# A macaron transformer block on eight cores: nine dummy matmuls between the transposes of the last tiles

## The chip, the cores and the metric

The kernel runs on all 8 cores of one Trainium2 chip, two dies of four cores each. Every core works on its own sequence of 512 tokens by 128 features and shares nothing with the others. The metric is device time in microseconds of the slowest core, smaller is better.

## The reference

For each of the 8 sequences (512 x 128, fp32):

```python
def spectral(x):                     # twice, before and after the block
    real = x @ cos(theta + theta_noise); imag = x @ sin(phi + phi_noise)
    return sqrt(real * real + imag * imag)

x = x + 0.5 * spectral(layernorm(x))
y = layernorm(x)
h = y + attention(layernorm(y) * g1 + b1)      # 16 heads of 8, rope, causal window of 128 back
z = layernorm(h) * g2 + b2
x = x + h + (silu(z @ w1) * (z @ w3)) @ w2     # hidden 352, padded to 384 in the kernel
x = x + 0.5 * spectral(layernorm(x))
```

## The kernel before, in words

The 512 tokens are four tiles of 128. The first part (spectral step, norms, projections) goes in three units of 1, 1 and 2 tiles; attention goes in five groups of three or four blocks of 32 queries; everything behind attention goes tile by tile, tiles 0 to 3. Each engine has its order written out by hand, and the engines meet at semaphores; no planner moves anything. So an instruction that has no wait of its own on TensorE runs as soon as the ones ahead of it on TensorE are through, and what stands behind it waits for it.

`keep_warm(n, bank)` (L875 to L879) issues n dummy matmuls: the bf16 identity as weights, the same identity four times over as the 512 moving columns, into a PSUM bank that nobody reads afterwards. The kernel before calls it near its start only, 17 dummies in all (their matmul has the line L878 in the profile).

The change lies in the tail, where tile 0 is already done up to its last spectral step and tiles 1 to 3 leave attention together. TensorE's order there is `weigh(9)` (the last weighted sum of values, L1015), `project_out(1)`, `attn_T(2)`, `weighedT(3)`, `project_out(2)`, `attn_T(3)`, `normed2T(1)`, `project_out(3)`, `hidden(1)`, `normed2T(2)`, `hidden_gate(1)`, and so on. What these do for a tile:

- `weighedT` (L1025) turns the attention output so that tokens are rows; VectorE's `normalise` (L722, L725) divides by the softmax sum and writes attn.
- `attn_T` (transpose, L883) turns attn; ScalarE copies it to attnT; `project_out` (L1047) multiplies by wo; VectorE's `residual` (L731) makes h and `h_stats` (L628, L632) its mean and variance.
- ScalarE's `h_ln` and `h_exp` make the reciprocal deviation. n2 is the normed h: for tile 1 on GpSimd (L295), for tiles 2 and 3 on VectorE (L739). The trace names it n.
- `normed2T` (transpose, L883) turns n2, ScalarE copies it to n2T with the gain and the bias, `hidden` (L1056) and `hidden_gate` (L1061) are the two projections to 384 features, `project_down` (L1067) the one back. `turned_x2` (L883) and `spectral_2` (L1077) are the last spectral step.

ScalarE's order in the same stretch is o_copy(3), attn_T(2), h_ln(1), h_exp(1), attn_T(3), h_ln(2), h_exp(2), normed2T(1), h_ln(3), h_exp(3), normed2T(2), sigmoid steps of tile 1. VectorE's is residual(1), h_stats(1), normalise(3), residual(2), h_stats(2), norm2(2), residual(3), h_stats(3), clamp_up(1). All ScalarE activations have one line, L336. The output bank `OUT_BANK` holds the weighted sums of attention; `weighedT(3)` waits until ScalarE has copied the last of them out, so the bank is free behind it.

Of the kernel before, what the change touches and what calls it, by code (L numbers as in the profile page):

```python
# [58 lines left out]
def build(nc, x, angles, qkv, tables, late, out):  # L59
    ctx = ExitStack()  # L60
    with ctx:
# [71 lines left out]
        S0, S1, S2, S3, OUT_BANK, TURN_BANK, X, Y = (ps[:, i, :] for i in range(8))  # L133
# [68 lines left out]
        def tile_cols(t):  # L202
            return slice(t * P, (t + 1) * P)
# [669 lines left out]
        def _(pe):  # L873
            mm = nc.tensor.matmul

            def keep_warm(n, bank):
                for _ in range(n):
                    mm(bank.rearrange("p (b n) -> p b n", b=4), ident_b[:, :], ident_b[:].unsqueeze(1).to_broadcast([P, 4, P]),  # L878
                       start=True, stop=True)  # L879

            def transposes(bank, src, lo, hi, done):
                for t in range(lo, hi):
                    ins = nc.tensor.transpose(bank[:, (t - lo) * P:(t - lo + 1) * P], src[:, t, :], ident[:, :])  # L883
                ins.then_inc(done, 1)
# [134 lines left out]
            def weighedT(t):  # L1019
                pe.wait_ge(o_out, t + 1)  # L1020
                if t > 0:
                    pe.wait_ge(attn_done, t)
                pick = ident[:].rearrange("p (b c) -> p b c", b=2)[:, :, 0:VC]
                for a in range(2):
                    ins = mm(TURN_BANK[:, 2 * VC * a:2 * VC * (a + 1)], o_sb[:, t, a, :], pick, start=True, stop=True)  # L1025
                ins.then_inc(oT_mm, 1)

            def attn_T(t):
                pe.wait_ge(attn_done, t + 1)
                if t == 0:  # L1030
                    pe.wait_ge(rot_out[1], 3)
                if t == 1:
                    pe.wait_ge(xT_out[1], 1)
                if t == 2:
                    pe.wait_ge(exp_done, QUADS * (NG - 1) + 2)
                if t == 3:
                    pe.wait_ge(exp_done, QUADS * NG)
                transposes(ATTN_BANK[t], attn, t, t + 1, attnT_mm)

            def project_out(t):  # L1040
                pe.wait_ge(attnT_out, t + 1)
                if t == 0:
                    pe.wait_ge(late_in, 16)
                    pe.wait_ge(vbd_ready, 8)
                if t == 1:
                    pe.wait_ge(sq_out[1], 1)
                mm(WO_BANK[t][:, 0:P], attnT[:, tile_cols(t)], wo, start=True, stop=True).then_inc(wo_mm, 1)  # L1047

            def normed2T(t):
                pe.wait_ge(*((n2_pool, t + 1) if t < POOL_NORMS else (n2_dve, t + 1 - POOL_NORMS)))  # L1050
                transposes(N2_BANK[t], n2, t, t + 1, n2T_mm)

            def hidden(t):
                pe.wait_ge(n2T_out, t + 1)
                for c in range(CHUNKS):
                    ins = mm(UP_BANK[t][:, c * P:(c + 1) * P], w1[:, c * P:(c + 1) * P], n2T[:, tile_cols(t)], start=True, stop=True)  # L1056
                ins.then_inc(up_mm, 1)
# [115 lines left out]
            project_out(1)  # L1173
            attn_T(2)
            weighedT(3)
            project_out(2)
            attn_T(3)
            normed2T(1)
            project_out(3)
            hidden(1)  # L1180
            normed2T(2)
            hidden_gate(1)
# [63 lines left out]
```

## Time and profile before

| | us |
|---|---|
| three runs | 69.40, 69.38, 68.79 (median 69.38) |
| the profiled execution | 69.92 |
| span of its slowest core (6), first to last instruction | 68.0 |
| spans of the other cores | 66.0 to 67.1 |
| busy on the slowest core: TensorE, VectorE, ScalarE, GpSimd | 58.2, 49.0, 46.7, 17.9 |

The profiled execution lies 1.9 us above the span of its slowest core: what is around the instructions. PE is TensorE's matmuls, PEld its weight loads, DVE VectorE, ACT ScalarE, POOL GpSimd. An fp32 matmul shows as two matmul records. The ends of matmul records are modelled and hold the time until the result has drained, so records of successive matmuls overlap: the step from start to start is what one costs in a stream.

### The profile page before, as it was taken

The numbers are of one execution on the slowest core, as the hardware profiler recorded it, in microseconds if no ns is written. First come the engines' busy times: TensorE is split into PE (matmuls) and PEld (weight loads), VectorE is DVE, ScalarE is ACT, GpSimd is POOL, SyncE is SP. The second block draws the span as 40 slices with busy tenths as digits, with TensorE's granted clock in tenths as the row PEclk, the third lists the DMA queues.
The fourth block names the chain that finished last, engine by engine and source line by source line (L and its number), as shares of the span: only waits on it lengthen the run. The fifth ranks groups of instructions, "written<-read, shape, count | busy, mean of one in ns | idle before, by whom it ended". The sixth has DMA issues, their size and how long they took to land.

```text
span 68.0 us, 1878 instructions; the slowest of 8 cores (66.0 to 68.0 us)
## 1 busy us (share of the span) xinstructions
PE 58.2 (85%) x729; PEld 43.5 (64%) x729; DVE 49.0 (72%) x132; ACT 46.7 (69%) x136; POOL 17.9 (26%) x38
## 2 busy tenths in 40 slices
PE   0869979798999999999999999999975999999400
PEld 0316537274876787886789788899743999866100
DVE  1219514489899998999999997999496356784540
ACT  0702999969489999966720991499347498998850
POOL 5601602631698440000340005002046105002000
PEclk9999999999999999999999999999999559999995
DMA  0784089100000000000000000000100000000111
GB/s 0 148 220 155 2 275 338 78 0 0 10 10 0 0 10 0 0 10 0 0 0 0 10 0 0 0 0 10 39 0 0 0 0 0 0 10 0 39 39 39
DMA packets 1720, 2.45 MB, mean 36 GB/s; under 512 B 176, under 2 KB 1200, under 8 KB 1712
## 3 DMA queue, kind: packets, MB, share of 16 engines
q1 hardware_dynamic: 1424, 1.70, 8.0%
q10 hardware_dynamic: 288, 0.63, 3.7%
q8 instruction: 6, 0.10, 0.6%
q14 instruction: 2, 0.02, 0.1%
HBM read 2.07 MB, written 0.26 MB: 34 GB/s over the span
## 4 chain that ended last, share of the span: by engine, by line
PE 56%; ACT 16%; DVE 14%; DMA 6%; issue 3%; POOL 1%; DVEq 0%
PE ps L1015 12%; PE ps L1056 6%; PE ps L981 6%; DMA xt<-x 6%; PE ps L992 6%; PE ps L928 5%; ACT mag L336 4%; PE ps L1061 4%; PE ps L1067 4%; PE ps L883 3%; DVE prob_T L717 3%; ACT ln_var L336 3%; DVE nmax L707 2%; PE ps L960 2%; PE ps L1025 2%
## 5 line engine op out<-in xcount | busy, mean ns | idle before, releaser
L336 ACT ACTIVATE prob<-ps 128x480 f32<-128x480 f32 (+1 forms) x20 | 10.5, 578 | 5.8 <-PE ps L992 5.8
L707 DVE TENSOR_REDUCE nmax<-ps 128x3 fp32r<-128x480 f32 (+1 forms) x20 | 12.0, 654 | 0.8 <-PE ps L981 0.6
L717 DVE STREAM_TRANSPOSE prob_T<-prob 128x480 f32<-128x480 f32 (+1 forms) x20 | 12.3, 657 | 0.2
L1015 PE MATMUL ps<-prob_T,v_heads 128*36 128x96 f32 (+3 forms) x256 | 9.7, 227 | 0.1
L1015 PEld LDWEIGHTS ps<-prob_T,v_heads 128*36 128x36 f32 x256 | 8.8, 113 | 1.2 <-issue 0.5
L878 PE MATMUL ps<-ident_b 128*128 128x512 bf16 x17 | 6.7, 513 | 1.9 <-POOL ident_b L244 1.9
L992 PE MATMUL ps<-nmax,ident_r 128*128 128x480 f32 (+1 forms) x20 | 7.4, 432 | 0.1
L336 ACT ACTIVATE ln_var<-mv,const_col 128x1 f32<-128x1 f32 (+1 forms) x17 | 4.6, 289 | 2.4 <-DVE mv L632 2.3
L981 PE MATMUL ps<-rope,q_heads 32*128 32x160 f32 (+4 forms) x128 | 5.6, 304 | 0.0
L981 PEld LDWEIGHTS ps<-rope,q_heads 32*128 32x128 f32 x128 | 4.4, 185 | 0.9 <-ACT q_heads L336 0.3
L1056 PE MATMUL ps<-n2T,late_sb 128*128 128x128 f32 x24 | 4.6, 342 | 0.3 <-ACT n2T L336 0.3
L300 POOL TENSOR_TENSOR hxy<-h,x 128x128 f32<-128x128 f32 x4 | 1.8, 456 | 11.5 <-DVE h L731 11.5
L928 PE MATMUL ps<-n1T,qkv_sb 128*128 128x128 f32 (+1 forms) x24 | 4.5, 324 | 0.2 <-ACT n1T L336 0.2
L305 POOL TENSOR_TENSOR gated<-weighted,sig 128x384 f32<-128x384 f32 x2 | 2.0, 1002 | 10.0 <-ACT sig L336 10.0
L1056 PEld LDWEIGHTS ps<-n2T,late_sb 128*128 128x128 f32 x24 | 3.9, 244 | 0.6 <-ACT n2T L336 0.5
L878 PEld LDWEIGHTS ps<-ident_b 128*128 128x128 bf16 x17 | 2.1, 128 | 3.5 <-POOL ident_b L244 1.9
L992 PEld LDWEIGHTS ps<-nmax,ident_r 128*128 128x128 f32 x20 | 3.5, 189 | 0.9 <-DVE nmax L707 0.4
L1061 PE MATMUL ps<-n2T,late_sb 128*128 128x128 f32 x24 | 4.0, 313 | 0.0
L290 POOL TENSOR_SCALAR y<-x,mv,rstd 128x128 f32<-128x128 f32 x4 | 3.2, 796 | 3.2 <-ACT rstd L336 3.2
L336 ACT ACTIVATE q_heads<-rope,qkv_sb 128x128 f32<-128x128 f32 (+1 forms) x11 | 4.0, 450 | 0.0
L928 PEld LDWEIGHTS ps<-n1T,qkv_sb 128*128 128x128 f32 x24 | 3.3, 190 | 0.8 <-ACT n1T L336 0.6
L1067 PE MATMUL ps<-late_sb,gated 128*128 128x128 f32 x24 | 3.6, 288 | 0.2
(100 smaller groups left out, 115.5 us busy)
## 6 DMA issues: line engine op xcount, KB each, us to landing
late_sb<-late SPq DMA_DIRECT2D x1, 640.0 KB, 5.9
cos_sin<-tables SPq DMA_DIRECT2D x1, 512.0 KB, 4.7
qkv_sb<-qkv ACTq DMA_DIRECT2D x1, 358.0 KB, 5.3
raw<-angles ACTq DMA_DIRECT2D x1, 256.0 KB, 4.3
out<-x SPq DMA_DIRECT2D x4, 64.0 KB, 1.5
xt<-x SPq DMA_DIRECT2D x2, 64.0 KB, 4.3
xt<-x SPq DMA_DIRECT2D x1, 128.0 KB, 5.2
```

What stands on the lines that cost most here:

```text
L290: g.tensor_scalar(y[:, t], x1[:, t], mv[:, 1, t, 0:1], rstd[:, 1, t:t + 1], ALU.subtract, ALU.mult).then_inc(y_ready, 1)
L336: return nc.scalar.activation(*a, **k)
L707: v.tensor_reduce(nmax[:, g, i, 0:n], SCORE_BANK[i][:, 0:n * cs].rearrange("p (j c) -> p j c", c=cs), AX, ALU.max, negate=True).then_inc(m ...
L717: v.transpose(dst, src).then_inc(turned, 1)
L878: mm(bank.rearrange("p (b n) -> p b n", b=4), ident_b[:, :], ident_b[:].unsqueeze(1).to_broadcast([P, 4, P]), start=True, stop=True)
L928: ins = mm(PROJ_BANK[k][i][:, at + m * n:at + (m + 1) * n], weights, n1T[:, cols(k)], start=True, stop=True)
L981: ins = mm(SCORE_BANK[i][:, (m + 1) * cs - keys:(m + 1) * cs], q_heads[part, j].rearrange("p c n -> p (c n)"), rope[part, 1, low:low + key ...
L992: mm(SCORE_BANK[i][:, 0:n * cs].rearrange("p (j c) -> p j c", c=cs), ident_r[:, :], nmax[:, g, i, 0:n].unsqueeze(2).to_broadcast([P, n, cs ...
L1015: ins = mm(dst, v_heads[:, j, 2 * a + b, :], turned_blocks(2 * a + b, col, high - low), start=(j == first), stop=True, skip_group_check=True)
L1056: ins = mm(UP_BANK[t][:, c * P:(c + 1) * P], w1[:, c * P:(c + 1) * P], n2T[:, tile_cols(t)], start=True, stop=True)
L1061: ins = mm(GATE_BANK[t][:, c * P:(c + 1) * P], w3[:, c * P:(c + 1) * P], n2T[:, tile_cols(t)], start=True, stop=True)
L1067: ins = mm(DOWN_BANK[t][:, 0:P], gated[:, t, c * P:(c + 1) * P], w2[:, c * P:(c + 1) * P], start=(c == 0), stop=(c == CHUNKS - 1))
```

## The change

Nine dummy matmuls in four places of TensorE's order, into the output bank. No wait is added or removed, and no other engine's order is touched.

```diff
             project_out(1)
             attn_T(2)
             weighedT(3)
+            keep_warm(1, OUT_BANK)
             project_out(2)
+            keep_warm(3, OUT_BANK)
             attn_T(3)
+            keep_warm(3, OUT_BANK)
             normed2T(1)
             project_out(3)
+            keep_warm(2, OUT_BANK)
             hidden(1)
             normed2T(2)
             hidden_gate(1)
```

## Rows read from the trace of the kernel before

**Rows 1.** Spans and mean granted clock by core: core 0, 1, 5 and 6.

```profile
core 0: 67.1 us, clock 0.960
core 1: 66.3 us, clock 1.000
core 5: 66.7 us, clock 1.000
core 6: 68.0 us, clock 0.961
```

**Rows 2.** The page, granted clock in 40 slices of 1.7 us, core 6.

```profile
PEclk9999999999999999999999999999999559999995
```

**Rows 3.** Busy by window, core 6: window, length, engines' busy, clock, DMA share, GB/s.

```profile
50.00:51.00 1.00, 0.55 (x3) 0.17 (x2) 0.93 (x5) 0.50 (x3) 0.32 (x2) 1.00 0.00 0
51.00:52.00 1.00, 0.45 (x3) 0.36 (x3) 0.37 (x3) 0.85 (x4) 0.92 (x2) 1.00 0.00 0
52.00:53.00 1.00, 0.68 (x4) 0.57 (x4) 0.93 (x4) 0.38 (x1) 0.46 (x1) 0.77 0.00 0
53.00:54.00 1.00, 1.00 (x7) 1.00 (x6) 0.01 (x1) 0.50 (x2) 0.00 (x0) 0.50 0.00 0
...
56.00:57.00 1.00, 1.00 (x11) 1.00 (x10) 0.60 (x2) 0.76 (x2) 0.51 (x1) 1.00 0.00 0
```

**Rows 4.** The same view of core 0, one window.

```profile
51.00:52.00 1.00, 0.68 (x5) 0.49 (x4) 0.88 (x4) 0.48 (x2) 0.37 (x2) 0.77 0.00 0
```

**Rows 5.** The same view of core 1, two windows.

```profile
50.00:51.00 1.00, 0.41 (x4) 0.33 (x3) 0.40 (x2) 0.77 (x3) 1.00 (x2) 1.00 0.00 0
...
52.00:53.00 1.00, 1.00 (x12) 1.00 (x10) 0.61 (x3) 0.81 (x3) 0.12 (x1) 1.00 0.00 0
```

**Rows 6.** The chain that ended last, core 1: start, length, what.

```profile
51.55 0.95 PE ps L1056 x6
```

**Rows 7.** Timeline of TensorE, core 1, its last matmuls: start, length, instruction.

```profile
61.61 0.70 PE L1077 MATMUL ps<-spec_c,xT 128*128 128x256 f32 x2 [0.37 <-ACT xT L336]
```

**Rows 8.** Timeline of TensorE, core 6: hidden(1) and the last matmuls.

```profile
52.43 1.56 PE L1056 MATMUL ps<-n2T,late_sb 128*128 128x128 f32 x6 [0.33 <-ACT n2T L336]
...
63.35 0.70 PE L1077 MATMUL ps<-spec_c,xT 128*128 128x256 f32 x2 [0.37 <-ACT xT L336]
```

**Rows 9.** Timeline of TensorE, core 6, the dummies at its start.

```profile
1.92 2.31 PE L878 MATMUL ps<-ident_b 128*128 128x512 bf16 x5 [1.92 <-POOL ident_b L244]
...
8.25 0.38 PE L878 MATMUL ps<-ident_b 128*128 128x512 bf16 x1
...
14.53 1.24 PE L878 MATMUL ps<-ident_b 128*128 128x512 bf16 x5
```

**Rows 10.** Timeline of all engines, core 6, where the nine go in.

```profile
49.00 0.27 PE L883 MATMUL ps<-ident,attn 128*128 128x128 f32 x1
...
49.79 0.43 PE L1047 MATMUL ps<-late_sb,attnT 128*128 128x128 f32 x2
...
50.28 0.29 DVE L725 TENSOR_TENSOR attn<-ps,rden 128x128 f32<-128x128 f32 x1
...
50.49 0.28 DVE L731 TENSOR_TENSOR h<-ps,y 128x128 f32<-128x128 f32 x1
50.63 0.33 PE L883 MATMUL ps<-ident,attn 128*128 128x128 f32 x1 [0.41 <-DVE attn L725]
50.70 0.80 POOL L295 TENSOR_SCALAR n<-h,mv,rstd 128x128 f32<-128x128 f32 x1 [0.68 <-ACT rstd L336]
...
50.99 0.28 ACT L336 ACTIVATE attnT<-ps 128x128 f32<-128x128 f32 x1 [0.40 <-PE ps L883]
...
51.35 0.29 ACT L336 ACTIVATE ln_var<-mv,const_col 128x1 f32<-128x1 f32 x1
...
51.55 0.33 PE L883 MATMUL ps<-ident,n 128*128 128x128 f32 x1 [0.60 <-POOL n L295]
...
51.92 0.46 ACT L336 ACTIVATE n2T<-ps,qkv_sb 128x128 f32<-128x128 f32 x1
```

## The prediction, made before the kernel was built

> **What bounds the kernel now.** I read the cores first [rows 1]. Seven spans lie between 66.0 and 67.1 us, core 6 has 68.0, and it sets the time. Its mean granted clock is 0.961 and core 0's is 0.960, while cores 1 and 5 have 1.000. So the reader looks for the place where core 6 lost its clock. The page's clock line [rows 2] shows two slices at half, at about 52.7 to 56 us, and the full clock from the first slice to there; the last slice is at half too, where TensorE has nothing left to do. The busy times by window [rows 3] put the fall into 52 to 53 us and the rise before 56: 2.4 GHz, then 1.2 GHz, then 2.4 again. Before the fall TensorE was busy 0.55, 0.45 and 0.68 of a us, after it all the time. Core 0 shows the same fall a us earlier [rows 4], also right behind its thin stretch. Core 1 has a stretch just as thin (0.41 of a us) and keeps the full clock [rows 5]. So the thin stretch goes with the fall but does not force it; two of eight cores were hit.
>
> What does the fall cost? hidden(1) starts at 51.55 on core 1 and at 52.43 on core 6, the last matmul at 61.61 and 63.35 [rows 6 to 8]. That is 10.06 us at the full clock against 10.92 with the fall: **0.86 us**. The rest of core 6's lateness, 0.88 us at hidden(1), was there before the tail, and the change does not touch it. Without the fall core 6 would have a span of 67.2 us and would still be the last.
>
> The thin stretch itself [rows 10] is a ladder between engines, and TensorE is a small part of it: VectorE writes h and its statistics, ScalarE the deviation, GpSimd n2 of tile 1 (start 50.70, 0.80 us), TensorE turns it at 51.55, ScalarE copies from 51.92, hidden(1) starts at 52.43. TensorE waits 0.41, 0.60 and 0.33 us in it [rows 8, 10], 1.34 us in all, and that is where the dummies go.
>
> **The change, part by part.** Nothing is removed and no wait is added: the cost is TensorE's own order, and what stands behind it. *Price of one dummy.* Five in a row take 1.24 us where one alone takes 0.38 [rows 9], so the step at 2.4 GHz is (1.24 - 0.38) / 4 = 0.215 us. Five took 2.31 us at 1.2 GHz, 1.07 more, so there one costs about 0.215 + 1.07 / 5 = 0.43 us. Nine cost 1.94 us at the full clock.
>
> Now I walk along core 6 [rows 10].
>
> - *One ahead of project_out(2).* TensorE is not idle there, so project_out(2) slides from 49.79 to 50.00 and its result from 50.22 to 50.43. VectorE is busy with attn until 50.57 before it can take it for h. Cost nothing; without that cover it would be 0.215 us on h of tile 2.
> - *Three ahead of attn_T(3).* project_out(2) has streamed at about 50.25; three steps of 0.215 end at 50.90. Attn is ready at 50.57 and its transpose ran at 50.63: it is now late by 0.27. A transpose that comes right behind other work took 0.27 instead of 0.33 us, as its weights were loaded meanwhile (the one at 49.00), so its result is late by 0.21.
> - *What waits behind it on ScalarE.* The copy to attnT goes from 50.99 to 51.20 and ends at 51.48. h_ln(2) behind it started at 51.35, so it starts at 51.50: 0.06 us of slack between the two are eaten and 0.15 remain. From the start of h_ln(2) to the copy of n2T ScalarE is packed (0.57 us, of which h_ln(2) is 0.29 and h_exp(2) and the gaps are the rest), so the copy of n2T(1) can start at 52.07 instead of 51.92.
> - *Three ahead of normed2T(1).* They run from about 51.00 to 51.65. n2 is ready at 51.50, its transpose ran at 51.55 and is now late by 0.10, its result, again 0.06 shorter, by 0.04. ScalarE is later than that, so these three cost nothing more; if ScalarE were free they would cost 0.04.
> - *Two ahead of hidden(1).* project_out(3) has streamed by about 52.0, the two end at 52.45. n2T is there at 52.53, so they are hidden with 0.1 us to spare. hidden(1) starts at 52.58 instead of 52.43. No DMA is issued in any of this, and SP and GpSimd keep their order.
>
> So the dummies fill nearly all of the 1.34 us of waiting and delay hidden(1) by **0.15 us**. From there the chain goes on through hidden(1) on core 1 [rows 6], so the delay comes through in full. Its bounds: nothing at the lower end (an instruction ahead of others in an in-order queue makes none of them earlier), and 1.94 - 1.34 = 0.60 us at the upper end, if each had to pay for itself beyond the idle time. I take 0.15, since it comes from the steps themselves; its weakest part is that a dummy's weight load stays hidden, as it did in rows 9.
>
> *The clock.* If the filled stretch holds the clock, the fall goes, minus 0.86 us on a core that had it. No row of this trace has a stretch that was thin and then filled, so the two ends are nothing and 0.86; I take 0.86, since both falls stand right behind the thin stretch and none stands in the dense 20 us before it [rows 2].
>
> A rule speaks against this. The Trainium skill (TensorE: Matmul & The Clock Gate, section "Why this matters for your kernels") says that the clock drops mid-kernel after long idle gaps between bursts of matmuls, far longer than the gaps here. By it the falls would have another cause and the dummies would bring nothing, which is the first rival below. The row disagrees with it as far as it goes: the clock fell with no gap over 0.60 us ahead of it.
>
> **The sum.** Profiled execution, 69.92 us: core 6 loses 0.86 and pays 0.15, span 67.3, time 69.2. Core 5 would be at 66.9, core 1 at 66.5. The median of the runs, 69.38, answers to a span of 67.5 with the same 1.9 us around it, so its slowest core was not quite as unlucky. In a new run the slowest core lies between one as late as core 6 (67.3 + 1.9 = 69.2) and one like core 5 (66.9 + 1.9 = 68.8). I forecast **69.0 us**, 0.5% under the median.
>
> **The rivals.**
>
> - *The clock still falls (0.17).* What takes it down is not the waiting, as the rule says, and core 1, with the same gaps and no fall, speaks for that. Then 69.38 + 0.15 = 69.5 us.
> - *The clock holds, but the dummies cost up to 0.60 us (0.10),* because weight loads and the turns between dummy and transpose add up: 69.0 + 0.45 = 69.45 us. For it: no row has a dummy between two fp32 transposes.
> - *Slower (0.09): the clock falls inside the dummies.* Core 0's fall stands a us earlier in its time than core 6's, and nothing pins it behind the thin stretch. If it comes at about 50.4 on core 6's scale, the eight dummies from there cost 0.43 each, 3.44 us, against 1.34 us of waiting: 2.1 us late, 71.3 us or so. It decides as soon as the fall lies before the third dummy ahead of attn_T(3); it needs the dense matmuls before 49 us and the first dummies to count for nothing.
> - *The change does not meet the slowest core (0.04).* Where the slowest core is merely late and not throttled, the fall is not there to remove: 69.38 + 0.15 = 69.5 us.
>
> **How the numbers follow.** The forecast has 0.60. Its own range is 68.5 to 69.4: which core is late changes from run to run (68.79 was measured already), and the delay may be 0 to 0.3. The range 68.5 to 69.8 takes in the first, second and fourth rival and leaves out the slower one and some of the edges. A change of 1%, 0.7 us, is about what a measurement of this kernel can tell from none. Faster by over 1% means under 68.7: 0.27 of the forecast's 0.60 and 0.02 of the second rival, 0.29. Slower by over 1%, over 70.1: the third rival's 0.09 and 0.03 of the first, 0.12. The rest is 0.59.
>
> **What the changed profile would show.** Clock: all eight cores at the full clock from the start of the tail to their last matmul; a half slice at 52 to 56 us on any core refutes the central step. Delay: from the copy into h of tile 1 to hidden(1) 0.15 us more than before; the idle time ahead of L883 and L1056 in the tail gone on TensorE; the copy of attnT of tile 3 0.2 us later against h of tile 1. From hidden(1) to the last matmul 10.06 us on every core. The prediction is wrong if hidden(1) is late by 0.4 us or more, or if a core without a fall is the slowest in the runs of before as often as not.

## The result: 68.53 us after 69.26, 1.3% faster

The median of six runs is 68.53 us (68.34 to 69.91), beside 69.26 us for the kernel before (68.79 to 69.45). The ratio is 0.9873, with a 95% interval of 0.984 to 0.9906. The ratio leaves out slow runs, two of the six here (69.44 and 69.91 us), each with one core more than a us behind the others. The forecast of 69.0 us said 0.5%, and gave a gain of more than 1% a chance of 0.29. The way was right and the time lies in the range, but the gain is more than twice the one forecast.

The profiled execution of the changed kernel took 68.42 us. First its cores (span, mean granted clock):

```profile
core 0: 66.3 us, clock 0.994
core 1: 66.5 us, clock 1.000
...
core 4: 66.6 us, clock 0.981
...
core 6: 66.3 us, clock 0.979
```

All eight lie between 66.2 and 66.6 us, and no clock is near the 0.96 of [rows 1]. The page's clock line, of core 4, against [rows 2]:

```profile
PEclk9999999999999999999999999999999999999975
```

The two slices at half are gone; what is left at the end lies behind the last matmul. That is also how a core comes to a mean of 0.98 without a fall in the tail. Now the timeline of core 0 where the dummies went in (start, length, engine, instruction); these rows answer to [rows 10]:

```profile
48.33 0.29 DVE L731 TENSOR_TENSOR h<-ps,y 128x128 f32<-128x128 f32 x1 [0.81 <-PE ps L1047]
...
48.92 0.38 PE L878 MATMUL ps<-ident_b 128*128 128x512 bf16 x1
...
49.13 0.38 PE L1047 MATMUL ps<-late_sb,attnT 128*128 128x128 f32 x2
...
49.35 0.81 PE L878 MATMUL ps<-ident_b 128*128 128x512 bf16 x3
...
50.00 0.27 PE L883 MATMUL ps<-ident,attn 128*128 128x128 f32 x1
...
50.11 0.81 PE L878 MATMUL ps<-ident_b 128*128 128x512 bf16 x3
...
50.31 0.28 ACT L336 ACTIVATE attnT<-ps 128x128 f32<-128x128 f32 x1 [0.59 <-PE ps L883]
50.48 0.29 ACT L336 ACTIVATE ln_var<-mv,const_col 128x1 f32<-128x1 f32 x1
...
50.76 0.27 PE L883 MATMUL ps<-ident,n 128*128 128x128 f32 x1
...
51.07 0.46 ACT L336 ACTIVATE n2T<-ps,qkv_sb 128x128 f32<-128x128 f32 x1
```

Starts are best read as distances from h of tile 1, whose chain no dummy touches. On core 6 of before it stands here:

```profile
49.20 0.29 DVE L731 TENSOR_TENSOR h<-ps,y 128x128 f32<-128x128 f32 x1 [0.81 <-PE ps L1047]
```

From it to the copy of attnT of tile 3 it was 50.99 - 49.20 = 1.79 us, and 1.79 or 1.80 on the other cores; now it is 50.31 - 48.33 = 1.98. So that copy is late by 0.19, as forecast (0.21). But h_ln(2) starts only 0.17 us behind it, while the copy's own record still runs, and the copy of n2T comes 2.74 us behind h of tile 1 instead of 2.72. hidden(1) and the last matmul, core 0:

```profile
51.58 0.94 PE L1056 MATMUL ps<-n2T,late_sb 128*128 128x128 f32 x6
...
61.65 0.70 PE L1077 MATMUL ps<-spec_c,xT 128*128 128x256 f32 x2 [0.37 <-ACT xT L336]
```

hidden(1) is 3.25 us behind h of tile 1, against 3.23 before: the nine dummies cost **0.02 us**, not 0.15. From there to the last matmul it is 10.06 or 10.07 us on every core. Core 6 of before needed 10.92 [rows 8]. The 0.86 us of the fall are gone in full.

### The profile page after: what moved, and what is told of

It is laid out like the page before. It is cut to its first block, busy times and chain, and to the rows that moved or that the text cites. A ratio compares the mean times of both kernels' runs of the same rounds, so it can differ in the third digit from the quotient of the medians.

```text
span 66.6 us, 1896 instructions; the slowest of 8 cores (66.2 to 66.6 us)
## 1 busy us (share of the span) xinstructions
PE 57.7 (87%) x738; PEld 42.6 (64%) x738; DVE 49.1 (74%) x132; ACT 46.5 (70%) x136; POOL 17.8 (27%) x38
## 4 chain that ended last, share of the span: by engine, by line
PE 59%; ACT 17%; DVE 14%; issue 4%; POOL 1%; POOLq 0%; DVEq 0%
PE ps L1015 12%; PE ps L878 8%; PE ps L981 6%; PE ps L992 6%; PE ps L928 6%; ACT mag L336 4%; PE ps L1067 4%; PE ps L1056 4%; DVE prob_T L717 3%; PE ps L1025 3%; PE ps L883 3%; DVE nmax L707 3%; ACT sig L336 3%; PE ps L960 3%; ACT ln_var L336 2%
## 5 line engine op out<-in xcount | busy, mean ns | idle before, releaser
L878 PE MATMUL ps<-ident_b 128*128 128x512 bf16 x26 | 8.8, 450 | 1.9 <-POOL ident_b L244 1.9
L878 PEld LDWEIGHTS ps<-ident_b 128*128 128x128 bf16 x26 | 3.0, 117 | 3.7 <-POOL ident_b L244 1.9
L1056 PE MATMUL ps<-n2T,late_sb 128*128 128x128 f32 x24 | 3.7, 292 | 0.4 <-ACT n2T L336 0.4
L1056 PEld LDWEIGHTS ps<-n2T,late_sb 128*128 128x128 f32 x24 | 3.0, 190 | 1.1 <-ACT n2T L336 1.0
L336 ACT ACTIVATE v_heads<-ps,qkv_sb 128x256 f32<-128x256 f32 x8 | 3.3, 496 | 0.2
```

What stands on the lines that cost most here:

```text
L336: return nc.scalar.activation(*a, **k)
```

## Experiments

Two theories at first. **A**: filling the thin stretch holds the clock, and that is the whole gain. **C**: the falls have another cause and were missing from one profile by chance. A fall can be counted in every run, since each core's mean clock is recorded: a core that fell in the tail has 0.969 or less, one that did not has 0.979 or more, and nothing lies between; in the profiles every core counted so shows the fall in its windows. In the 52 runs of the kernel before that went beside these experiments, on three chips, 164 of 416 cores fell, 39%; on the chip on which the changed kernel was timed again it was 101 of 248. In 51 runs at least one did, and in 43 a fallen core was the slowest. The median span of a fallen core was 67.3 us, of the others 66.4.

### Nine narrow dummies (narrow9)

```diff
+            def keep_warm_narrow(n, bank):
+                for _ in range(n):
+                    mm(bank[:, 0:BQ], ident_b[:, :], ident_b[:, 0:BQ], start=True, stop=True)
```

called in place of `keep_warm` at the four places.

> The nine dummies stay where they are, but each moves 32 columns instead of 512 (keep_warm_narrow). Theory A (filling the thin stretch holds the clock): the stretch stays nearly as thin as before, so one to three of the eight cores still fall to 1.2 GHz near hidden(1), with 10.92 us from hidden(1) to the last matmul on them and 10.06 on the others; hidden(1) not later than in the kernel before; time as before, 69.1 to 69.4 us. Rival B (instructions in the gaps are enough, however short): no core falls, 68.4 to 68.6 us. Rival C (the falls have nothing to do with this stretch and were absent from the profile after by chance): falls as in A, but then late5 and first4 show them just as often.

Measured: 69.48 us, ratio 1.000 (0.9966 to 1.0035), 15 of 80 cores fell, some core in each of the ten runs. Busy times by window of core 4, which fell (window, length, PE, PEld, DVE, ACT, POOL, clock, DMA share, GB/s):

```profile
50.00:51.00 1.00, 0.47 (x7) 0.37 (x6) 0.44 (x2) 0.73 (x3) 1.00 (x2) 1.00 0.00 0
51.00:52.00 1.00, 0.71 (x7) 0.60 (x6) 0.86 (x4) 0.50 (x2) 0.39 (x2) 0.84 0.00 0
52.00:53.00 1.00, 1.00 (x7) 1.00 (x7) 0.17 (x1) 0.50 (x2) 0.15 (x1) 0.50 0.00 0
```

Seven matmuls stand in the first window instead of three, and the engine is still idle half of it. On that core hidden(1) started at 51.60 and the last matmul at 62.52, 10.92 us. Instructions in the gaps are not enough; rival B falls. They do something, though: 19% of the cores fell, and 38% (40 of 104) in the runs of the kernel before beside them. The time does not show it, as each run kept a fallen core, and in four of the ten the slowest was a late core of another kind (see the last experiment).

### Parts of the nine (late5, first4, late3, late1, one_each)

Each has `keep_warm` with other numbers at the four places: ahead of project_out(2), attn_T(3), normed2T(1) and hidden(1).

```diff
-            1, 3, 3, 2     (the changed kernel)
+            0, 0, 3, 2     late5
+            1, 3, 0, 0     first4
+            0, 0, 3, 0     late3
+            0, 0, 1, 0     late1
+            1, 1, 1, 1     one_each, one_each_again
```

> Only the five dummies behind attn_T(3): 3 ahead of normed2T(1), 2 ahead of hidden(1). Theory A: the two later waits of TensorE (0.60 and 0.33 us of 1.34) are filled, the first (0.41) stays; if that is enough no core falls and the time is 68.4 to 68.6 us, if not a fallen core shows 10.92 us and the time is 69.1 or more. The copy of attnT of tile 3 goes back to 1.79 us behind h of tile 1 (1.98 in the kernel after), hidden(1) to 3.23 (3.25). Rival C: falls on about two of eight cores, 69.2 us.

> Only the four dummies ahead of attn_T(3): 1 ahead of project_out(2), 3 ahead of attn_T(3). The copy of attnT of tile 3 stays late (1.98 us behind h of tile 1), hidden(1) is not (3.23). Theory A: only 0.41 of 1.34 us of waiting is filled, so a core whose fall is due can still fall: 69.1 to 69.4 us. If four are as good as nine: no fall, 68.4 to 68.6 us. Rival C: falls on about two of eight cores.

> Only the three dummies ahead of normed2T(1), in the longest wait of TensorE (0.60 us). Theory A: the fewer dummies, the more falls; narrow9 had 15 of 80 and the kernel before 40 of 104. I expect a few falls, 2 to 10%, so that many runs have none: 68.5 to 69.0 us. If one filled gap is enough: no falls, 68.5 us. If three are too few: a third of the cores fall, 69.3 us. hidden(1) at 3.23 us.

> One dummy at each of the four places, 0.86 us of them instead of 1.94. No delay: hidden(1) at 3.23 us behind h of tile 1, the copy of attnT of tile 3 at 1.79. Theory A: no or hardly any falls, as in first4, which has as many dummies in other places: 68.5 us. If the places matter and one long filled gap is needed: falls as in narrow9, 15 to 20% of the cores, and 69.2 us.

> One dummy at each place, timed again for the comparison with nine. It saves the 0.02 us of delay and nothing else: the same time as the changed kernel within what can be measured, no falls. If four are on the edge of being too few, a fall shows in some of the runs (none in 40 cores so far).

> A single dummy, ahead of normed2T(1). Theory A (the more of the stretch is filled, the fewer falls): between the kernel before (63 falls on 168 cores) and late3 (none on 32), about one core in ten, 69.0 us. If one is as good as three: no falls, 68.5 us. If one is nothing: a third of the cores, 69.3 us.

| kernel | dummies | cores fallen | median us | ratio to before (95%) |
|---|---|---|---|---|
| before | 0 | 164 of 416 | 69.28, 69.34, 69.36 | |
| narrow9 | 9 narrow | 15 of 80 | 69.48 | 1.000 (0.9966 to 1.0035) |
| late1 | 1 | 9 of 80 | 69.08 | 0.992 (0.9878 to 0.9963) |
| late3 | 3 | 0 of 32 | 68.59 | 0.9896 (0.9862 to 0.993) |
| first4 | 4 | 0 of 32 | 68.63 | 0.9869 (0.9827 to 0.9912) |
| one_each | 4 | 0 of 40 | 68.54 | 0.9904 (0.9871 to 0.9937) |
| one_each_again | 4 | 0 of 64 | 68.59 | 0.9925 (0.9884 to 0.9966) |
| late5 | 5 | 0 of 32 | 68.50 | 0.9856 (0.9819 to 0.9893) |
| the changed kernel | 9 | 0 of 48 | 68.53 | 0.9873 (0.984 to 0.9906) |

Theory C falls: with 39% of the cores falling as before, independently of each other, none on 48 cores would be a chance of 0.61 to the 48th. The falls become fewer as more dummies go in, and whether they go in early (first4) or late (late5, late3) makes no difference that these runs show. A rate of a few per cent would not show in 32 cores. My expectation of first4 was wrong in its first half: I thought that a core whose fall was due could still fall. That of late3 was wrong too, as I expected a few falls. The single dummy of late1 removes most of the falls but not all, and in six of its ten runs there was one. Those six took 69.06 to 69.82 us (in two of them a late core was the slowest), the four without one 68.41 to 68.73. So the median lies between: a kernel whose time is that of the slowest of eight cores keeps the loss in a run as long as one core has it. The ratio, 0.992, does not tell late1 from one_each_again. Busy times by window of late1's core 6, fallen in spite of its dummy (columns as above):

```profile
51.00:52.00 1.00, 0.67 (x5) 0.48 (x5) 0.74 (x3) 0.65 (x2) 0.38 (x2) 0.97 0.00 0
52.00:53.00 1.00, 1.00 (x6) 1.00 (x6) 0.28 (x2) 0.50 (x2) 0.31 (x1) 0.50 0.00 0
```

The distance from h of tile 1 to hidden(1) is 3.23 us in late5, first4, late3, late1 and one_each alike (3.22 or 3.23 by core), 0.02 less than with nine. Three to five dummies are as good as nine as far as these times tell.

### The changed kernel again (after_again)

No edit to the changed kernel.

> The changed kernel once more (1, 3, 3, 2), beside the others on one chip: 68.4 to 68.6 us, no core falls, ratio to the kernel before 0.985 to 0.99.

Measured: 68.63 us, ratio 0.9914 (0.9884 to 0.9943), 0 of 80 cores fell, and none of the ten runs had a late core. It is a little less than the 0.9873 of the first comparison, with overlapping intervals. one_each_again beside it gave 68.59 us.

### Nine dummies in a dense place (dense9)

```diff
             weigh(9)
+            pe.wait_ge(exp_done, QUADS * (NG - 1) + 2)
+            keep_warm(9, S1)
             project_out(1)
```

> Nine dummies of full width, but all of them ahead of project_out(1), where TensorE is dense anyway; the thin stretch behind it stays as in the kernel before. They go into score bank S1 and wait for a softmax step that is long done. Theory A (it is the filling of the thin stretch that holds the clock): hidden(1) comes 3.2 us behind h of tile 1, about a third of the cores fall as in the kernel before (40 of 104), and the time is 69.36 + 1.94 = 71.2 us. If nine dummies anywhere near are enough: no core falls, 68.45 + 1.94 = 70.4 us.

Measured: 71.29 us, ratio 1.0262 (1.0209 to 1.0315), 10 of 24 cores fell. The timeline of TensorE on core 5, a fallen one:

```profile
48.02 2.12 PE L878 MATMUL ps<-ident_b 128*128 128x512 bf16 x9
49.97 0.38 PE L1047 MATMUL ps<-late_sb,attnT 128*128 128x128 f32 x2
...
51.76 0.33 PE L883 MATMUL ps<-ident,attn 128*128 128x128 f32 x1 [0.43 <-DVE attn L725]
52.75 0.33 PE L883 MATMUL ps<-ident,n 128*128 128x128 f32 x1 [0.67 <-POOL n L295]
```

The nine stand in one block and cost their full 1.95 us (48.02 to 49.97), and the waits behind them are about as they were (0.43 and 0.67 us here, 0.41 and 0.60 in [rows 10]). The same nine dummies, with their end 1.8 us ahead of the first wait's end, hold nothing. So it is the place, the filling of the thin stretch, and not the work as such.

### Twice the dummies (double18)

```diff
-            keep_warm 1, 3, 3, 2
+            keep_warm 2, 6, 6, 4
```

> Twice the dummies at each place: 2, 6, 6, 4. The idle time of TensorE is used up by the nine, so the second nine have to be paid in full: 9 times 0.215 = 1.94 us less the 0.06 us that were left ahead of hidden(1), which then comes 3.25 + 1.88 = 5.13 us behind h of tile 1. No core falls; 68.45 + 1.88 = 70.3 us.

Measured: 70.24 us in its one run, no core fallen. The timeline of TensorE on core 0, with h of tile 1 at 48.59:

```profile
49.84 1.46 PE L878 MATMUL ps<-ident_b 128*128 128x512 bf16 x6
51.13 0.27 PE L883 MATMUL ps<-ident,attn 128*128 128x128 f32 x1
51.24 1.46 PE L878 MATMUL ps<-ident_b 128*128 128x512 bf16 x6
52.54 0.27 PE L883 MATMUL ps<-ident,n 128*128 128x128 f32 x1
...
52.87 1.03 PE L878 MATMUL ps<-ident_b 128*128 128x512 bf16 x4
53.73 0.50 PE L1056 MATMUL ps<-n2T,late_sb 128*128 128x128 f32 x3
```

hidden(1) comes 5.14 us behind h of tile 1, where 5.13 was expected. Every step is a multiple of 0.215 us: six take 1.29 from the first start to the transpose behind them. This settles the price of a dummy, 1.89 us for the second nine, and that the first nine had used up the room that was free. That room was 1.92 us (1.94 of dummies cost 0.02), and not the 1.34 us that the profile shows as waiting.

### One dummy moved forward (early42)

```diff
-            keep_warm 1, 3, 3, 2
+            keep_warm 1, 4, 2, 2
```

> One dummy moved from behind attn_T(3) to ahead of it: 1, 4, 2, 2. It tests how much slack ScalarE has between the copy of attnT of tile 3 and h_ln(2). If a ScalarE step is its recorded duration (0.28 us and a gap, as in the prediction), hidden(1) comes 3.25 + 0.34 = 3.6 us behind h of tile 1. If ScalarE issues the next activation 0.17 us behind the start of the copy, as the kernel after shows, the copy moves from 1.98 to 2.20, h_ln(2) to 2.37 and hidden(1) to 3.45. If only TensorE's own order counts, hidden(1) stays at 3.25. No core falls.

Measured: 68.80 us in its one run, no core fallen. ScalarE's timeline, core 4, with h of tile 1 at 48.36:

```profile
50.56 0.28 ACT L336 ACTIVATE attnT<-ps 128x128 f32<-128x128 f32 x1 [0.80 <-PE ps L883]
50.73 0.28 ACT L336 ACTIVATE ln_var<-mv,const_col 128x1 f32<-128x1 f32 x1
51.05 0.20 ACT L336 ACTIVATE rstd<-ln_var 128x1 f32<-128x1 f32 x1
51.16 0.44 ACT L336 ACTIVATE n2T<-ps,qkv_sb 128x128 f32<-128x128 f32 x1
```

The copy of attnT came at 2.20 as expected, but hidden(1) at 3.29 (3.31 at most on the other cores), against 3.6 and 3.45 that the two readings by ScalarE gave: both were too dear. The third reading, that only TensorE's own order counts, gave 3.25 and came nearest. h_ln(2) starts 0.17 us behind the copy, h_exp(2), which needs h_ln(2)'s result, 0.32 us behind that, and the copy of n2T 0.11 us behind h_exp(2), whose record is 0.20 long. Before the change that last distance was 0.24 us (50.53 to 50.77 on that core), as the copy waited for its transpose. So there were two slacks on ScalarE: about 0.19 us (0.36 from the copy to h_ln(2) before, 0.17 now) and 0.13. I had counted one of 0.06.

### One dummy fewer at the start (lean_start)

```diff
             turned_x(0)
-            keep_warm(2, S3)
+            keep_warm(1, S3)
             centred_x()
```

on top of one_each. The chain of the changed kernel's slowest core has these two dummies on it, 0.85 us at 1.2 GHz.

> One dummy at each of the four places, and at the kernel's start one dummy instead of two behind turned_x(0), as those two stand on the chain that ended last (0.85 us at 1.2 GHz ahead of centred_x). ScalarE's spec_w waits for its angles until about 5.9 us, so of 0.43 us at most 0.15 to 0.3 come through: 68.2 to 68.4 us. If the clock then rises later, what is won at 5 us is lost behind it and the time is that of one_each, 68.5 us.

Measured: a median of 69.50 us over twelve runs, while one_each_again beside it had 68.59. The ratio, 0.9919 (0.9872 to 0.9966), is no better than one_each_again's 0.9925, and rests on only five of the twelve runs. No core fell in the tail. Instead 12 of 96 cores were late, with spans of 67.2 to 68.1 us at clocks of 0.979 and more; in the kernels with filled gaps and the old start it was 6 of 336. So the attempt failed, and not in the way I had named: most cores are as before (the median span is 66.5 us), and one in eight is 0.7 to 1.6 us above that.

What a late core is shows in the profile of one_each_again, whose core 6 was one (span 68.0 us, clock 0.980). The timeline of TensorE at its start:

```profile
4.24 1.06 PE L878 MATMUL ps<-ident_b 128*128 128x512 bf16 x2
...
6.67 0.47 PE L883 MATMUL ps<-ident,xt 128*128 128x128 f32 x1 [0.94 <-DMA xt<-x]
...
6.93 1.06 PE L878 MATMUL ps<-ident_b 128*128 128x512 bf16 x2
...
9.92 1.00 PE L878 MATMUL ps<-ident_b 128*128 128x512 bf16 x2
```

and the same of core 0 (span 66.3 us):

```profile
4.23 1.06 PE L878 MATMUL ps<-ident_b 128*128 128x512 bf16 x2
...
5.69 0.59 PE L878 MATMUL ps<-ident_b 128*128 128x512 bf16 x2
```

Two dummies take 1.06 us at 1.2 GHz and 0.59 at 2.4. Core 0 has the full clock by 5.69, core 6 not before 9.92. The page's clock line prints a 9 for all of these slices, on core 6 too, so at the start the clock has to be read from the steps of the dummies; by [rows 9] the same holds for [rows 2], which the prediction read as the full clock from the first slice on. Ahead of the late rise, TensorE waited 0.94 us on core 6 for its second piece of x. h of tile 1 came at 50.00 on it and at 48.34 on core 0, 1.66 us apart, and nothing behind that differs. Core 7 of late1 shows the same (its dummies at 9.62 still took 1.05 us, span 67.8), and so does core 0 of dense9.

What the late rise costs can be told apart from the wait, as two cores of kernels that are alike up to the tail turned their second x at the same time. Core 5 of early42:

```profile
6.35 0.33 PE L883 MATMUL ps<-ident,xt 128*128 128x128 f32 x1 [0.84 <-DMA xt<-x]
...
6.52 0.59 PE L878 MATMUL ps<-ident_b 128*128 128x512 bf16 x2
```

and core 7 of late1:

```profile
6.36 0.48 PE L883 MATMUL ps<-ident,xt 128*128 128x128 f32 x1 [0.64 <-DMA xt<-x]
...
6.63 1.06 PE L878 MATMUL ps<-ident_b 128*128 128x512 bf16 x2
```

h of tile 1 came at 48.85 on the first and at 49.74 on the second, so 0.89 us go with the late rise. The wait for x does not bring it about by itself: it was 0.94, 0.64 and 0.71 us on the three late cores, but 0.84 on core 5 of early42 and on core 2 of first4, which had the full clock by 6.52 and 6.37.

That lean_start's late cores are of this kind is argued from their spans and clocks; its profile caught none.

## Why the prediction was half right

- **The fall is what the slowest core loses, 0.86 us.** Right: 10.92 and 10.06 before, 10.06 or 10.07 on all cores after, and 10.92 or 10.93 on the fallen cores of narrow9, 10.07 or 10.08 on its others.
- **Filling the stretch holds the clock.** Right: 0 of 128 cores in the two comparisons of the changed kernel, 164 of 416 before. dense9 shows that it is the filling of this stretch and not the added work. First rival (the clock still falls): excluded. The rule of the Trainium skill (TensorE: Matmul & The Clock Gate, "Why this matters for your kernels"), that it takes long idle gaps to lose the clock, would have let these cores keep it. The rows of this case differ, and they decide: the clock fell behind waits of 0.41, 0.60 and 0.33 us, and went on falling on 19% of the cores when these waits had narrow matmuls in them.
- **The delay of 0.15 us.** Wrong in size; it is 0.02. The steps on TensorE were right (against h of tile 1 the transpose of attn is late by 0.24 where 0.27 was forecast, that of n2 by 0.08 where 0.10 was, the last two dummies are hidden). The reading behind "What waits behind it on ScalarE" was wrong: I took a recorded duration of 0.28 us as the time until the next activation can start. It starts after 0.17 or 0.11 us where it does not need the result. So h_exp(2) came 2.48 us behind h of tile 1 both before and after, and the 0.02 us that are left are TensorE's: its transpose of n2 is late by 0.08 and 0.06 shorter. That is the term of 0.04 which I took to be hidden behind ScalarE.
- **The second rival, up to 0.60 us of delay:** excluded by the same rows. It took TensorE's 1.34 us of waiting for all the room there was, and 1.92 us of dummies fitted in. **The slower rival, the clock falling inside the dummies:** with three or more full dummies in the thin stretch no core fell at all. **The change does not meet the slowest core:** in 9 of 52 runs of the kernel before the slowest core was not a fallen one (in one of them no core had fallen). So it is real, but too seldom to set the median.
- **The sum.** This is the step that failed: the forecast said 0.38 us less (69.38 to 69.0), and 0.73 were measured (69.26 to 68.53). The mechanism was right, but one term was sized wrong, the span of the slowest core once the fall is gone. I set it between 66.9 and 67.3 us, the middle 67.1; the median of the six was 66.7. Of these 0.4 us, 0.13 are the delay above. The other 0.27 are core 6's lateness, 0.88 us at hidden(1), which I carried half into the forecast as if a core that late were ordinary. One profile has eight cores but only one draw of its slowest. Most of that lateness is a wait for input at the very start, on core 6 of before:

```profile
4.81 0.47 PE L883 MATMUL ps<-ident,xt 128*128 128x128 f32 x1 [0.57 <-DMA xt<-x]
```

  On core 1 this transpose ran at 4.02, so 0.79 of the 0.88 us are there already. In the ten runs of after_again the slowest core had 66.5 to 67.1 us. The rest of the distance to 68.53, under 0.1 us, is that the time around the span was 1.81 us on average and not 1.9.
- **The other half of the same step:** I read two fallen cores of eight as a thing that may or may not hit a run. At 39% per core it hits 51 runs of 52, so nearly its whole price stood in the median of before, and 0.73 of the 0.86 us came back.

## What to carry to other kernels

Where the time is that of the slowest of many cores, multiply: an event on one core in three is in nearly every run, and removing most of it brings only a part. Fill the waits of TensorE up to the time at which its next operand is ready and no further: here the first nine dummies, 1.94 us of work, cost 0.02 us, and each of the next nine cost 0.21. Four do here what nine do. Before costing a chain on ScalarE by its records, look for two activations in a row in the same trace and take the distance between their starts.

## What the hardware showed that was not expected

- The clock fell on 39% of the cores behind a stretch in which TensorE never waited longer than 0.60 us at once. With one dummy in it 11% fell, with nine narrow ones 19%, with three or more full ones none (344 cores in late3, first4, late5, one_each twice, early42, double18 and the changed kernel twice, and lean_start's 96).
- The first rise of the clock can come some 4 us later on one core than on another. Such a core was 1.66 us late in the tail, with a wait of 0.94 us for its input ahead of it. Between two cores whose input came at the same time, 0.89 us went with the late rise. In the kernel before this hides among the falls, and once they are gone it is the largest thing left that differs between cores. What decides it stays open: one dummy fewer at the start went with 12 late cores of 96 instead of 6 of 336.
- Activations that do not depend on each other start 0.11 to 0.17 us apart while each is recorded at 0.20 to 0.28 us.
